# Stage weights loaded one stage ahead, a bias added in another stage, small matrix products gathered

## The edit

Four things. The self-attention weights are loaded halfway through the context attention, the routing weights during self attention, and the first two experts' weights at the start of routing, where VectorE also splits the first expert. The addition of beta2 to the residual moves from GpSimd in routing to GpSimd in self attention, which now stores the shifted rows. In self attention the groups of plain scores and of weighing alternate with each other and with nothing else; the plain scores get a PSUM bank of their own, and the output projection shares one with the qubit projection. In routing the low part of the tokens is taken from PSUM instead of from a copy in SBUF.

```diff
 # context attention, SP
+                    if i == G // 2:
+                        for n, dst in t["blocks_in"].items():
+                            sp.dma_start(dst[:], w[n]).then_inc(blocks_in, 16)
+                sp.wait_ge(blocks_in, 16 * len(t["blocks_in"]))
 # self attention, SP
-                for n, dst in loads.items():
-                    sp.dma_start(dst[:], w[n]).then_inc(w_in, 16)
...
                 for n, dst in folds.items():
                     sp.dma_start(dst[:], w[n]).then_inc(folds_in, 16)
+                for n, dst in nxt.items():
+                    sp.dma_start(dst[:], w[n]).then_inc(nxt_in, 16)
 # self attention, GpSimd
-                pool.wait_ge(w_in, 16 * len(loads))
+                pool.wait_ge(nxt_in, 16 * len(nxt))
...
+                def residual_shifted(i):
+                    pool.wait_ge(s["x1_out"], i + 1)
+                    if i >= 2:
+                        pool.wait_ge(x1_stored[i % 2], 16 * (i // 2))
+                    nc.gpsimd.tensor_tensor(x1_b[:, i % 2], x1[:, i % 2], nxt["beta2"][:], ALU.add).then_inc(s["x1_b_out"], 1)
...
                         deviation1(i)
                         keep(i)
+                        residual_shifted(i)
 # self attention, TensorE
                 def plain(i, r):
...
-                    elif i >= 2:
-                        pe.wait_ge(s["u_out"], i - 1)
+                    elif i:
+                        pe.wait_ge(s["logit_out"], i)
...
                 def output(i):
                     pe.wait_ge(s["att_out"], 2 * (i + 1))
-                    pe.wait_ge(s["logit_out"], min(i + 2, N2))
+                    if i:
+                        pe.wait_ge(s["qm_out"], i)
+                    else:
+                        pe.wait_ge(s["fold_out"], 4)
...
                 for i in range(N2 + LAST):
                     if in_range(i):
                         turn_an(i)
-                    if in_range(i - 3):
-                        weigh(i - 3, 0)
                     if in_range(i - 1):
                         to_qubits(i - 1, 0)
-                    if in_range(i - 3):
-                        weigh(i - 3, 1)
-                    if in_range(i - 1):
                         to_qubits(i - 1, 1)
...
+                    for part in range(4):
+                        if in_range(i - 3):
+                            weigh(i - 3, part)
+                        if in_range(i - 1):
+                            plain(i - 1, part)
                     if in_range(i - 1):
                         dots(i - 1, 0)
                     if in_range(i - 4):
                         qubits(i - 4)
                     if in_range(i - 1):
                         dots(i - 1, 1)
...
 # self attention, VectorE (end of an iteration)
+                    if in_range(i - 2):
+                        probabilities(i - 2)
                     if in_range(i):
                         normalise(i)
                     if in_range(i - 1):
                         inverse_norms(i - 1)
                         spread_out(i - 1)
+                    if in_range(i - 2):
+                        turn_probs(i - 2)
+                    if in_range(i - 4):
+                        qubits_kept(i - 4)
                     if in_range(i - 3):
                         residual2(i - 3)
-                    if in_range(i - 2):
-                        probabilities(i - 2)
                     if in_range(i - 1):
                         scale(i - 1)
                         fidelity(i - 1)
-                    if in_range(i - 2):
-                        turn_probs(i - 2)
                     if in_range(i - 3):
                         statistics2(i - 3)
-                    if in_range(i - 4):
-                        qubits_kept(i - 4)
                     if in_range(i - 3):
                         normalise2(i - 3)
 # routing, SP
+                load(0)
+                for e in range(2):
+                    sp.dma_start(t["raw"][:, e], w["experts"][e:e + 1]).then_inc(raw_in, 16)
 # routing, GpSimd
-                def residual(i):
...
-                    nc.gpsimd.tensor_tensor(x1_b[:, i % 2], x1[:, i % 3], loads["beta2"][:], ALU.add).then_inc(s["x1b_out"], 1)
 # routing, VectorE
-                    nc.vector.tensor_tensor(t["c_lo"][:, :, tokens(i)], c_t[:, i % 2], t["c_hi"][:, :, tokens(i)].bitcast(F32), ALU.subtract)\
+                    nc.vector.tensor_tensor(t["c_lo"][:, :, tokens(i)], c_ps[i % 2][:].rearrange("p (k n) -> p k n", k=KT), t["c_hi"][:, :, tokens(i)].bitcast(F32), ALU.subtract)\
...
-                dve.wait_ge(w_in, 16 * len(loads))
+                dve.wait_ge(raw_in, 32)
+                for which in range(3):
+                    high, low_part = t["w_hi"][:, 0, which], t["w_lo"][:, 0, which]
+                    nc.vector.tensor_copy(high, t["raw"][:, 0, which]).then_inc(s["w_hi_out"], 1)
+                    dve.wait_ge(s["w_hi_out"], which + 1)
+                    nc.vector.tensor_tensor(low_part, t["raw"][:, 0, which], high.bitcast(F32), ALU.subtract).then_inc(s["w_lo_out"], 1)
 # experts, VectorE
-                for which in range(3):
-                    convert(0, which)
-                    convert_rest(0, which)
```

More of the change, by code:

```diff
@@ L118, in phase_attend @@
         ones_in = sem("ones_in")
+        blocks_in = sem("blocks_in")
         preset = sem("preset")
@@ L565, in phase_blocks @@
         sem = semaphores(nc, ctx)
-        loads = {n: sb(n + "_c", list(w[n].shape)) for n in ("w_concat", "wq_self", "wk_self", "wv_self", "w_c2q", "b_qk", "b_c2q", "b_v",
-                                                             "bo", "mask_c", "same", "ident_s", "wo", "g1", "beta1")}
+        loads, nxt = t["blocks_in"], t["route_in"]
         folds = {n: sb(n + "_c", list(w[n].shape)) for n in ("w1_t", "wm", "b1", "bm", "wqo_t", "w2", "b2")}
@@ L576, in phase_blocks @@
         x1 = sb("x1", [P, 2, 2, D])
+        x1_b = sb("x1_b", [P, 2, 2, D])
         stats = sb("stats_c", [P, 2, 2, 6])
@@ L620, in phase_blocks @@
         c_dots_ps = bank(pb, "c_dots_ps")
-        u_plain_ps = bank(pb, "u_plain_ps")
-        qm_ps = bank(pb, "qm_ps")
+        plain_ps = bank(pb, "plain_ps")
+        u_qm_ps = bank(pb, "u_qm_ps")
         vt_q_ps = bank(pb, "vt_q_ps")
         n2_ps = bank(pb, "n2_ps")
-        w_in = sem("w_in_c")
+        nxt_in = sem("nxt_in_c")
         folds_in = sem("folds_in_c")
@@ L655, in store @@
                 def store(i):
-                    sp.wait_ge(s["x1_out"], i + 1)
-                    sp.dma_start(x1_dram[tokens(i), :].rearrange("(j p) d -> p j d", p=P), x1[:, i % 2]).then_inc(x1_stored[i % 2], 16)
+                    sp.wait_ge(s["x1_b_out"], i + 1)
+                    sp.dma_start(x1_dram[tokens(i), :].rearrange("(j p) d -> p j d", p=P), x1_b[:, i % 2]).then_inc(x1_stored[i % 2], 16)
                 load(0)
@@ L693, in gain @@
                     pool.wait_ge(s["un_out"], i + 1)
-                    nc.gpsimd.tensor_tensor(ug[:, i % 2], un[:, i % 2], loads["g1"][:], ALU.mult).then_inc(s["ug_out"], 1)
+                    nc.gpsimd.tensor_tensor(un[:, i % 2], un[:, i % 2], loads["g1"][:], ALU.mult).then_inc(s["ug_out"], 1)
                 def shift(i):
                     pool.wait_ge(s["ug_out"], i + 1)
-                    nc.gpsimd.tensor_tensor(t["q_all"][:, pair(i), :], ug[:, i % 2], loads["beta1"][:], ALU.add).then_inc(s["v1_out"], 1)
+                    nc.gpsimd.tensor_tensor(t["q_all"][:, pair(i), :], un[:, i % 2], loads["beta1"][:], ALU.add).then_inc(s["v1_out"], 1)
+                def residual_shifted(i):
[3 more added lines that the diff above has]
+                    nc.gpsimd.tensor_tensor(x1_b[:, i % 2], x1[:, i % 2], nxt["beta2"][:], ALU.add).then_inc(s["x1_b_out"], 1)
                 for i in range(N2 + LAST):
@@ L715, in fold @@
                         for f in range(FC):
-                            nc.tensor.matmul(qm_ps[:, NQ * k:NQ * (k + 1)], folds["w1_t"][:, f, P * k:P * (k + 1)], folds["wm"][:, f, :],
+                            nc.tensor.matmul(u_qm_ps[:, NQ * k:NQ * (k + 1)], folds["w1_t"][:, f, P * k:P * (k + 1)], folds["wm"][:, f, :],
                                              start=(f == 0), stop=(f == FC - 1))
                     for f in range(FC):
-                        nc.tensor.matmul(qm_ps[:, 16:16 + NQ], folds["b1"][:, f, :], folds["wm"][:, f, :], start=(f == 0), stop=(f == FC - 1))
+                        nc.tensor.matmul(u_qm_ps[:, 16:16 + NQ], folds["b1"][:, f, :], folds["wm"][:, f, :], start=(f == 0), stop=(f == FC - 1))
                     for f in range(FC):
-                        mm = nc.tensor.matmul(qm_ps[:, 256:512], folds["wqo_t"][:, f, :], folds["w2"][:, f, :], start=(f == 0), stop=(f == FC - 1))
+                        mm = nc.tensor.matmul(u_qm_ps[:, 256:512], folds["wqo_t"][:, f, :], folds["w2"][:, f, :], start=(f == 0), stop=(f == FC - 1))
                     mm.then_inc(s["folded"], 1)
@@ L821, in plain @@
```

(87 more changed lines are left out.)

40 lines of the change are left out of this document (4 added, 36 removed).

## The program it belongs to

```python
x = x + xattn(layernorm(x), ctx, ctx, ...)
x = x + attn(layernorm(x), ...)      # x1 = LN(x + heads@Wo + bo)*g1 + beta1
                                     # qm = (x1@W1 + b1)@Wm + bm ; qe = tanh(qm)*cos(qm*pi/4)
                                     # out = LN(x1 + (qe@Wqo + bqo)@W2 + b2)*g2 + beta2
x = x + ffn(layernorm(x), ...)       # sigmoid router, top 8 of 16, gated experts, shared expert
# aw = 0.5*fid*(1 + 0.1*sin(pi*fid)) + 0.5*(Q@K.T)/sqrt(32) ; probs = softmax(aw) ; heads = probs@V
```

## Baseline

| what | before |
|---|---|
| median of 3 runs | 2165.8 us (2164.76 to 2166.73) |
| profiled execution, its own time | 2178.45 us |
| span of the profile | 2176.6 us |
| busy: TensorE, VectorE, ScalarE, GpSimd | 91%, 59%, 37%, 18% |
| context attention, roughly | 0 to 423 us |
| self attention, roughly | 427 to 866 us, 22.9 us an iteration |
| qubits and routing, roughly | 866 to 1012 us, 7.9 us an iteration |
| experts, roughly | 1013 to 2176 us |

### One profiled run, no edit

One profiled execution on the slowest core, in us unless ns is written; L12 is line 12 of the kernel. 1 busy time (PEld: TensorE's weight loads), 2 busy tenths in 40 slices (PEclk: granted clock), 3 DMA queues, 4 the chain that ended last, 5 costly groups with the idle time before them and its releaser, 6 DMA issues.

```text
span 2176.6 us, 40807 instructions
## 1 busy us (share of the span) xinstructions
PE 1986.9 (91%) x15662; PEld 1517.2 (70%) x15712; DVE 1289.5 (59%) x3079; ACT 802.1 (37%) x1414; POOL 381.0 (18%) x665
## 2 busy tenths in 40 slices
PE   4899999679999995566999999999999999999998
PEld 3444444266666664344888888888888888888887
DVE  4778878425666663696555555555555555555554
ACT  2666666414545542343222222222222222222222
POOL 4555555001222221562000000000000000000000
PEclk9999999968999996556999999999999999999999
DMA  5444543120100100111000000000000000000002
GB/s 167 144 135 140 147 131 104 51 90 21 31 22 21 31 12 2 56 32 44 15 16 12 5 15 16 16 15 1 15 16 15 16 1 15 15 16 1 1 11 68
DMA packets 67953, 91.54 MB, mean 42 GB/s; under 512 B 10289, under 2 KB 43697, under 8 KB 67505
## 3 DMA queue, kind: packets, MB, share of 16 engines
q1 hardware_dynamic: 46256, 51.04, 7.8%
q10 hardware_dynamic: 21504, 37.88, 5.5%
HBM read 73.78 MB, written 14.73 MB: 41 GB/s over the span
## 4 chain that ended last, share of the span: by engine, by line
PE 53%; DMA 0%; issue 0%; DVE 0%; DVEq 0%
PE y_ps L1622 18%; PE gate_ps L1608 18%; PE up_ps L1608 17%; DMA raw<-in_experts 0%; DVE w_lo L1664 0%; DVE q_all L1689 0%; DVE w_hi L1660 0%; DVEq L1582 0%
## 5 line engine op out<-in xcount | busy, mean ns | idle before, releaser
L1647 ACT ACTIVATE silu<-gate_ps 128x512 f32<-128x512 f32 x272 | 162.4, 597 | 849.9 <-PE gate_ps L1608 849.9
L1673 DVE TENSOR_TENSOR h<-up_ps,silu 128x512 f32<-128x512 f32 x272 | 188.1, 692 | 449.7 <-PE up_ps L1608 449.7
L1622 PE MATMUL y_ps<-w_hi,h_hi 128*128 128x256 f32 x1088 | 307.6, 283 | 1.6 <-issue 1.6
L1622 PE MATMUL y_ps<-w_lo,h_hi 128*128 128x256 f32 x1088 | 307.4, 283 | 0.0
L1622 PE MATMUL y_ps<-w_hi,h_lo 128*128 128x256 f32 x1088 | 307.4, 282 | 0.0
L1689 DVE SCALAR_TENSOR_TENSOR q_all<-y_ps,comb_all,q_all 128x256 f32<-128x256 f32 x544 | 238.0, 479 | 72.9 <-PE y_ps L1622 72.2
L483 DVE TENSOR_REDUCE top<-s_ps 128x1 f32<-128x257 f32 x512 | 196.2, 414 | 74.0 <-PE s_ps L233 73.6
L1622 PEld LDWEIGHTS y_ps<-w_hi,h_hi 128*128 128x128 f32 x1088 | 207.7, 191 | 7.7 <-issue 1.8
L1622 PEld LDWEIGHTS y_ps<-w_lo,h_hi 128*128 128x128 f32 x1088 | 207.4, 191 | 6.7
L1622 PEld LDWEIGHTS y_ps<-w_hi,h_lo 128*128 128x128 f32 x1088 | 208.1, 191 | 0.0
L1680 DVE TENSOR_TENSOR h_lo<-h,h_hi 128x512 fp32r<-128x512 f32 x272 | 185.3, 681 | 0.0
(11 more groups left out here) (218 smaller groups left out, 3191.0 us busy)
## 6 DMA issues: line engine op xcount, KB each, us to landing
ctx_sb<-in_ctx_t ACTq DMA_DIRECT2D x32, 1028.0 KB, 6.1
raw<-in_experts SPq DMA_DIRECT2D x17, 768.0 KB, 4.2
parts_scratch<-kv_parts SPq DMA_DIRECT2D x96, 64.5 KB
k_stack<-parts_scratch SPq DMA_DIRECT2D x64, 96.8 KB
x_sb<-in_x ACTq DMA_DIRECT2D x32, 128.0 KB, 2.2
x_c<-in_x SPq DMA_DIRECT2D x16, 256.0 KB, 2.8
x_scratch<-x SPq DMA_DIRECT2D x16, 256.0 KB, 2.2
x_f<-x_scratch SPq DMA_DIRECT2D x16, 256.0 KB, 2.7
```

What stands on the lines that cost most here:

```text
L1622: mm = nc.tensor.matmul(y_ps[j % 2][:, c, :], hp[:, 2 * (j % 2) + half, P * c:P * (c + 1)], wp[:, e % 2, 2, half, :], start=(i == 0), stop ...
L1647: nc.scalar.activation(silu[:, u % 2], gate_ps[u % 2][:], ACT.Silu).then_inc(s["silu_out"], 1)
L1673: nc.vector.tensor_tensor(h[:, u % 2], up_ps[u % 2][:], silu[:, u % 2], ALU.mult).then_inc(s["h_out"], 1)
```

## Measured

Slower: a run takes 1.4% more time than it did.

The changed kernel takes 2195.49 us (2193.34 to 2201.2, 4 runs) beside 2166.27 us (2164.76 to 2167.84, 4 runs) before: ratio 1.0139, 95% interval 1.0116 to 1.0162. It is 29 us slower, where 31 us faster was forecast.

| stretch | before, us | after, us | difference | forecast |
|---|---|---|---|---|
| context attention | 425.5 | 436.0 | +10.5 | +1 |
| start of self attention to the fold's first product | 20.9 | 14.6 | -6.4 | -7 |
| from there to the qubit function | 420.0 | 441.6 | +21.7 | -8 |
| qubits and routing | 146.5 | 140.9 | -5.6 | -11.5 |
| experts | 1163.7 | 1158.5 | -5.2 | -5.5 |

What follows compares the result with a forecast made beforehand. Self attention was taken as bound by TensorE, routing by VectorE. The terms -7 + 1 - 5.5 + 4.5 - 16 - 8 = -31 us gave 2135 us, range 2115 to 2154.

Steps and rivals of the forecast that it cites:

- fewer changes of product size: Self attention, TensorE: seven fewer size changes at some 0.2 us each save 1.4 us of 22.9 an iteration.
- the wait for the qubit sums: Self attention: output projection waits for VectorE's kept qubit sums, 1 us too late; net saving 0.5 us an iteration, 8 us.
- its own 0.37 us a break: Self attention: eight products of 256 columns without a break take 0.37 us less than twice four.
- The way to the slower side named beforehand: Qubit-sum wait grows to 4 us, self attention loses 2.5 us an iteration, kernel near 2183 us; slower at all: 6%.
- 1 us for 15 more issues inside the context attention: Context attention: 15 more weight-transfer issues there give back 1 us.
- Routing's 16 us and 4.5 us: Routing: without GpSimd's addition 16 us off over some 15 iterations; waiting for two experts' weights and splitting one adds 4.5 us.
- The other joints: Stage starts with weights already loaded: about 7 us off at self attention, about 5.5 us off at the experts.

Runs made afterwards that it cites:

- the four kernels with spread small products: Kernel before; old loop put back, 2159.75 us; changed kernel with only TensorE's order put back, 2224.12 us; that plus a TensorE wait before the dot products, 2224.5 us.

## Looking back

### Why the prediction was wrong

- **The main step that failed: that fewer changes of product size save 1.4 us of each self-attention iteration, with only the wait for the qubit sums against it.** What the run of small products itself costs was put at nothing. It cost more than it saved: TensorE ran out of instructions inside it and ran at half clock behind it. With the old loop and the old sharing of PSUM banks put back and all else left changed, self attention went from 456.2 to 422.6 us and the kernel to 0.9956 of before. The changed iteration takes 24.64 us against 21.74 us with the old loop: TensorE is idle 2.13 us, not 0.51, and at half clock 8.72 us, not 1.14.
- **The wait inside the run was not thought of.** The run is 128 small products, 256 passes in the trace, with as many weight loads, some 2.5 us of work. In each iteration TensorE stood 1.0 to 2.4 us with no semaphore to wait for. With each group's 16 products of 32 columns replaced by 4 of 128 columns (which leaves out three in four of the wanted blocks) there was no such wait, so it depends on the number of instructions. That it is a wait for the fetch of instructions rests on its timing: in 12 of the 14 waits of more than 0.8 us a packet of 16,384 bytes was in flight on the queue that feeds TensorE its instructions, and TensorE went on 1.25 to 1.49 us after the packet's end. With the old loop the queue moved as many packets, 127, and the longest wait put down to "issue" was 0.2 us; so it is the density of the instructions and not their sum. The Trainium skill, "Runtime: NRT & Kernel Launch", section "Instruction fetch mechanics", says that instructions come in blocks of 16 KiB and that crossing a block is mostly hidden; the size agrees with the packets, the hiding does not hold for this run.
- **The clock was left out, and the profile before showed it near a fall** (granted clock 0.96 from 660 to 740 us). The saving was priced at full clock. The run puts the norms, the small products, the dots and the qubit projection behind one another, all of them products that move few columns or fill a small part of the array, and the clock fell in this stretch or just behind it. With 4 wide products for 16, spread over four column groups of the array so that the run stays short (1.9 us), TensorE still spent 6.83 us of each iteration at half clock, and four of nine falls came with no idle time in the 5 us ahead of them. In the kernel before, the small groups stood between full-size products, and only some iterations had a fall (2.27 us on average). The Trainium skill, "TensorE: Matmul & The Clock Gate", section "Why this matters for your kernels", warns of idle gaps between bursts; here no gap was needed, since with the wide products kept in one column group TensorE was busy 319.81 of 320 us at a clock of 0.78.
- **The saving itself was there, larger than forecast, and it was eaten.** A small group adds 0.58 us between full-size products and 0.29 us in the run, so eight groups save some 2.3 us an iteration, by an estimate from the starts of these products. The forecast of 1.4 us counted one change of size for each of seven breaks; by its own 0.37 us a break, which is a change there and one back, seven come to 2.6 us. If work at half clock takes twice its time, the 2.9 us that the changed iteration is longer than the old one come to 1.6 us more idle time, 3.5 us more for the half clock (8.10 us of it with TensorE busy, against 1.14), and 2.2 us saved. This too is an estimate. By the same working the four kernels with spread small products agree at 20.4 to 20.7 us of work an iteration, though they spent 1.1 to 5.1 us busy at half clock. The wait and the clock are not independent, and no run took away the clock's fall alone.
- **The wait for the kept qubit sums, put at 1 us, was real but hidden.** With TensorE's order alone put back and the bank still shared it took 3.9 us a time (38.9 us in 10), and the kernel 2224.12 us. In the changed kernel TensorE did not wait for those sums at all from 500 to 820 us. With 4 wide products for 16, and so without the wait for instructions, it waited 1.4 us a time (17.3 us in 12); which fits that the wait for instructions had hidden it. The way to the slower side named beforehand, this wait growing to 4 us and the kernel ending near 2183 us, is therefore not what happened: the direction agrees, the cause does not.
- **"1 us for 15 more issues inside the context attention" was 11.0 us.** The issues took 8 us on SyncE's queue ahead of the transfer of the maxima, which TensorE then awaited for 8.7 us. With the same loads at the end of SyncE's list the stage got its 11.0 us back.
- **Routing's 16 us and 4.5 us were mis-sized, and the mechanism was right.** Each subtraction fell from 1.80 to 0.68 us once GpSimd no longer added beta2 beside it, but the iteration only from 7.87 us to 7.83 and 6.74 us by turns, because VectorE then waited for ScalarE's scores. That gives some 9 us in 15 iterations, not 16. Waiting for two experts' weights and splitting one put the first sum 10.2 us after the start of routing, not 7.7, so 2.5 us and not 4.5. The whole stretch came to -5.6 us, not -11.5.
- **The other joints held:** with the weights already there, the start of self attention came to -6.4 us (-7 forecast) and the experts to -5.2 us (-5.5).

### What to carry to other kernels

Before gathering small products, count their instructions and their columns: the run here, 512 instructions in some 2.5 us, outran its supply, and TensorE's clock fell in or behind the stretch without full-size products, which the products behind it then paid. A TensorE that the profile shows busy may still be at half clock; look at the granted clock, and at waits for "issue" beside the packets of the instruction queue. Loads for a later stage belong where their queue has nothing urgent left, not in the middle of its list.

### What the runs showed of the hardware

- TensorE's granted clock fell to 0.50 in the midst of unbroken small products (at 677.7 us of the kernel with wide products in one column group, busy 0.50 of each 0.50 us), with no idle time before it.
- In the changed kernel TensorE stood 1.8 to 2.4 us around a packet of its instruction queue, and went on 1.25 to 1.49 us after the packet's end, 12 times from 500 to 820 us. Where the same instructions were spread over the iteration, no wait put down to "issue" was longer than 0.2 us.
- The 64 passes of 32x32 by 128 columns took 1.9 us a run when successive ones went to different column groups of the array, and 8.8 us, partly at half clock, when they stayed in one.
- A small VectorE product of 32 columns took 1.18 us in place of 0.19 us where GpSimd's multiplication by g2 (1.27 us) ran beside it; when the subtraction no longer met GpSimd, another instruction did.
